# Attention scores of two layers on the whole TensorE array, with zero-padded keys and dummy products

**Profiler page.** The page is one execution under the profiler, slowest core; times in us unless marked ns, Lnnn a source line. Parts: engine busy times, 40 slices in busy tenths (PEclk is TensorE's granted clock), DMA queues, the critical chain, the costliest instruction groups (busy, mean ns, idle before and its releaser), DMA issues.

```text
span 1163.5 us, 14010 instructions
## 1 busy us (share of the span) xinstructions
PE 993.0 (85%) x5356; PEld 583.3 (50%) x5356; DVE 671.9 (58%) x1220; ACT 465.9 (40%) x670; POOL 375.9 (32%) x281
## 2 busy tenths in 40 slices
PE   5999989697777679999999987778999999998777
PEld 3445444344443344555545467645455544556764
DVE  5644554554546436666755647644766675555763
ACT  2333334434455134444444433313444444543341
POOL 3122111000001015555544542301555554354320
PEclk9567566758688789999999988988999999998899
DMA  5000000000200020000000004000000000000000
GB/s 204 1 1 1 1 1 1 1 1 1 72 28 1 1 64 1 1 1 1 1 1 1 1 1 136 1 0 1 1 1 1 1 1 1 1 1 1 1 1 18
DMA packets 11229, 15.99 MB, mean 14 GB/s; under 512 B 827, under 2 KB 9116, under 8 KB 11036
## 3 DMA queue, kind: packets, MB, share of 16 engines
q1 hardware_dynamic: 11164, 15.11, 4.0%
HBM read 14.58 MB, written 0.52 MB: 13 GB/s over the span
## 4 chain that ended last, share of the span: by engine, by line
PE 68%; DVE 22%; ACT 6%; issue 4%; DMA 0%; POOL 0%; DVEq 0%; ACTq 0%
PE st L914 10%; PE oacc L930 10%; PE work L871 5%; PE oacc L1152 4%; PE work L888 4%; PE oacc L1163 3%; DVE mneg L1586 3%; PE work L878 3%; PE oacc L951 3%; DVE mneg L1531 2%; PE work L1174 2%; PE oacc L1021 2%; PE work L1057 2%; PE work L1184 2%; PE work L1129 1%
## 5 line engine op out<-in xcount | busy, mean ns | idle before, releaser
L1586 DVE TENSOR_REDUCE mneg<-work 128x2 f32<-128x1024 f32 x128 | 156.0, 1222 | 99.3 <-PE work L888 99.1
L795 POOL TENSOR_TENSOR psum<-psum,probs 128x1024 f32<-128x1024 f32 x64 | 151.1, 2361 | 67.4 <-ACT probs L1277 64.4
L1277 ACT ACTIVATE probs<-st 128x1024 f32<-128x1024 f32 x128 | 131.0, 1023 | 104.3 <-PE st L914 104.3
L795 POOL TENSOR_TENSOR psum<-probs 128x1024 f32<-128x1024 f32 x32 | 76.1, 2377 | 200.2 <-ACT probs L1277 200.2
L930 PE MATMUL oacc<-probs,v 128*64 128x512 f32 x512 | 139.7, 624 | 0.0
L806 POOL TENSOR_TENSOR x_res<-x_res,rows 128x512 f32<-128x512 f32 x20 | 25.8, 1288 | 206.8 <-DVE z L1432 202.6
L1327 ACT ACTIVATE probs<-work 77x1024 f32<-77x1024 f32 (+4 forms) x67 | 53.3, 809 | 89.9 <-PE work L1129 83.6
L1531 DVE TENSOR_REDUCE mneg<-work 128x8 f32<-128x616 f32 (+4 forms) x59 | 47.7, 817 | 65.7 <-PE work L1106 43.6
L1582 DVE TENSOR_TENSOR lo<-work,hi 128x1024 fp32r<-128x1024 f32 x32 | 39.2, 1224 | 79.2 <-ACT hi L1338 79.0
L888 PE MATMUL work<-hi 64*128 64x512 f32 x256 | 65.0, 505 | 5.8 <-DVE lo L1582 4.1
L767 POOL TENSOR_SCALAR_AFFINE_SELECT probs<-probs 128x256 f32<-128x256 f32 x64 | 26.0, 409 | 132.1 <-ACT probs L1327 132.1
(11 more groups left out here) (223 smaller groups left out, 2018.0 us busy)
## 6 DMA issues: line engine op xcount, KB each, us to landing
wa<-wts_in SPq DMA_DIRECT2D x2, 832.0 KB, 6.3
wb<-wts_in SPq DMA_DIRECT2D x1, 1344.0 KB, 11.3
rows<-rows_in SPq DMA_DIRECT2D x1, 896.0 KB, 6.7
w_l3m<-wts_in SPq DMA_DIRECT2D x1, 768.0 KB, 12.6
w_l2m<-wts_in SPq DMA_DIRECT2D x1, 768.0 KB, 4.2
x_res<-x_in SPq DMA_DIRECT2D x2, 256.0 KB, 4.0
w_l2m<-wts_in SPq DMA_DIRECT2D x1, 512.0 KB, 8.6
wa<-l2saq SPq DMA_DIRECT2D x1, 512.0 KB, 3.5
```

The costliest lines, as they stand in the source:

```text
L795: pool.tensor_tensor(total, one, probs2[:, u], ALU.add).then_inc(pair_added, 1)
L1277: act.activation(probs2[:, u], st[:, :, :], ACT.Exp, scale=HB ** -0.5).then_inc(st2_taken, 1)
L1586: dve.tensor_reduce(mneg[:, u, 0:HB + 1:HB], w[:, :, :], AX.X, ALU.max, negate=True).then_inc(work_free[it.slot], 1)
```

**Timings so far.**

| what | value |
|---|---|
| time, median of 3 runs (lowest, highest) | 1168.38 us (1162.9, 1170.74) |
| the profiled execution's own time | 1165.25 us |
| its span | 1163.5 us |
| mean granted TensorE clock | 0.866 |
| TensorE busy | 993.0 us (85% of the span) |
| VectorE, ScalarE, GpSimd busy | 671.9, 465.9, 375.9 us |
| chain that ended last | TensorE 68%, VectorE 22%, ScalarE 6%, issue 4% |

**Task.**

```python
# layer 0 (self-attention, cross-attention, MLP); HD = 8, H = 16
h = _layernorm(x, ln1_w, ln1_b)
qkv = (h @ qkv_w + qkv_b).reshape(B, T, 3, H, HD)
q, k, v = [qkv[:, :, i].transpose(0, 2, 1, 3) for i in range(3)]
attn = jnp.einsum('bhtd,bhsd->bhts', q, k) * scale
attn = jnp.where(causal[None, None], neg, attn)
attn = jnp.where(tgt_mask[:, None, None, :], neg, attn)
attn = jax.nn.softmax(attn, axis=-1)
sa = jnp.einsum('bhts,bhsd->bhtd', attn, v).transpose(0, 2, 1, 3).reshape(B, T, C)
x = x + sa @ proj_w + proj_b
h = _layernorm(x, ln2_w, ln2_b)
q = (h @ q_w + q_b)...; k = (enc @ k_w + k_b)...; v = (enc @ v_w + v_b)...   # 77 keys
...  # same softmax attention with enc_mask, projection, residual, MLP with gelu
# layer 1: cross-attention to the same 77 keys, projection, layer norm, MLP
# layers 2 and 3: 16 heads of 64, self-attention, cross-attention, gated MLP
```

**Change tried.** The keys of a quad are written to a small tile `k4` and copied by four DMA transfers, one for each head, into a tile cleared beforehand (`kp4` for self-attention, `ks4` for cross-attention), where a head's 32 rows are filled and the other 96 are zero. ScalarE's copy (`spread_keys`) goes. Score and maximum products then contract over all 128 rows against the query tile of all four heads; in the maximum products several heads' keys share one product where they fit into 512 columns. The units of a self step go from 8 to 6: the query blocks that have few keys, and the key blocks that have few queries, take four heads at once. The order of a step's jobs is changed to fit. Ahead of the first score product of each cross-attention step, TensorE makes three products of 512 columns (`stay_warm`) into the slot that the scores then overwrite.

```diff
-        ms = ((0, 1), (2, 3), (4, 5), (6, 7)) if g + 1 < QSTEPS else ((), (0,), (1,), ())
+        ms = range(6) if g + 1 < QSTEPS else (0, None, 1, None, None, None)
 
         def extra(place):
             for job in beside.get(place, ()):
                 put(*job)
 
-        def gap(k, between=None):
-            m = ms[k]
-            most(g + 1, *m[:1])
-            score(g, 2 * k)
-            if between is not None:
-                between()
-            most(g + 1, *m[1:])
-            score(g, 2 * k + 1)
+        def gap(k):
+            if ms[k] is not None:
+                most(g + 1, ms[k])
+            score(g, k)
 
         gap(0)
+        gap(1)
         if not first:
             weigh(g - 1, QT - 1)
             divide(g - 1)
         extra("start")
-        gap(1)
+        gap(2)
+        if ahead:
+            query(g + 2)
+        gap(3)
         weigh(g, 0)
         if not first:
             project(g - 1)
         extra("mid")
-        gap(2, (lambda: query(g + 2)) if ahead else None)
+        gap(4)
         weigh(g, 1)
-        gap(3)
-        weigh(g, 2)
         if ahead:
             split(g + 2)
+        gap(5)
+        weigh(g, 2)
         turn(g + 1)
...
+SELF_UNITS = ((0, (0, 1)), (0, (2, 3)), (1, (0, 1)), (1, (2, 3)), (2, (0, 1, 2, 3)), (3, (0, 1, 2, 3)))
+MOST_UNITS = ((0, (0, 1, 2, 3)), (1, (0, 1, 2, 3)), (2, (0, 1)), (2, (2, 3)), (3, (0, 1)), (3, (2, 3)))
+
...
+            def spread_keys(sec, s):
+
+                i = keys_no(sec, s)
+                sp.wait_ge(k_split, i + 1)
+                if i == 0:
+                    sp.wait_ge(blank, 3)
+                if i == QSTEPS:
+                    sp.wait_ge(zeroed, ZEROED)
+                width = T if sec == 0 else B * SP_
+                home = kp4[:, s % 3] if sec == 0 else ks4[:, s]
+                for j in range(4):
+                    r = slice(j * ROWS, (j + 1) * ROWS)
+                    sp.dma_start(home[r, j, 0:width].bitcast(F32),
+                                 k4[r, i % 2, 0:width].bitcast(F32)).then_inc(keys_spread, 16)
+
+            for s in range(QSTEPS):
+                spread_keys(0, s)
+            for s in range(QUADS):
+                spread_keys(1, s)
...
+            for i in range(3):
+                pool.memset(kp4[:, i].bitcast(F32), 0.0).then_inc(blank, 1)
             pool.memset(ks4[:].bitcast(F32), 0.0).then_inc(zeroed, 1)
             pool.memset(vc4[:], 0.0).then_inc(zeroed, 1)
...
             def largest_quad(it, sec, s, u):
                 b, n = divmod(s, QUADS)
-                q4 = qk4[:, quad_no(sec, s) % 3]
+                q = q4[:, quad_no(sec, s) % 3]
                 if u == 0:
                     pe.wait_ge(split_done, quad_no(sec, s) + 1)
-                    if sec:
-                        pe.wait_ge(keys_spread, (sec - 1) * QUADS + min(s, QUADS - 1) + 1)
+                    pe.wait_ge(keys_spread, 64 * (keys_no(sec, s) + 1))
                 w = open_item(it)
                 if sec:
                     for i in range(2):
                         t = 2 * u + i
-                        mm = pe.matmul(w[:, i, 0:4 * SP_], q4[:, 0, t * P:(t + 1) * P], ks4[:, n, :, b * SP_:(b + 1) * SP_],
+                        mm = pe.matmul(w[:, i, 0:4 * SP_], q[:, t * P:(t + 1) * P], ks4[:, n, :, b * SP_:(b + 1) * SP_],
                                        start=True, stop=True)
-                else:
-                    t, hp = divmod(u, 2)
-                    keys = (t + 1) * P
-                    for h in range(2):
-                        j = 2 * hp + h
-                        r = slice(j * ROWS, (j + 1) * ROWS)
-                        pe.matmul(w[:, h, 0:keys], q4[r, 0, t * P:keys], q4[r, 1, 0:keys], start=True, stop=False,
-                                  skip_group_check=True, tile_position=(j * ROWS, 0))
-                    for h in range(2):
-                        mm = pe.matmul(w[:, h, t * P:keys], ident_r[:], after_q[:], start=False, stop=True,
-                                       skip_group_check=True)
+                    mm.then_inc(work_full, 1)
+                    return
+                t, heads = MOST_UNITS[u]
+                keys = (t + 1) * P
+                each = (4, 2, 1, 1)[t]
+                for i, j in enumerate(heads[::each]):
+                    pe.matmul(w[:, i, 0:each * keys], q[:, t * P:keys], kp4[:, s % 3, j:j + each, 0:keys], start=True, stop=False,
+                              skip_group_check=True)
+                for i in range(len(heads) // each):
+                    mm = pe.matmul(w[:, i, 0:each * keys].rearrange("p (h k) -> p h k", h=each)[..., t * P:keys], ident_r[:],
+                                   after_q[:].unsqueeze(1).to_broadcast([P, each, P]), start=False, stop=True,
+                                   skip_group_check=True)
                 mm.then_inc(work_full, 1)
 
             def turn_quad(it, sec, s):
-                for u in range(8 if sec == 0 else 2)[-3:]:
+                for u in range(6 if sec == 0 else 2)[-3:]:
                     taken(deep.item("AM", sec, s, u))
                 w = open_item(it)
                 for t in range(QT):
                     mm = pe.transpose(w[:, 0, t * P:(t + 1) * P], mneg4[:, t, :], ident[:])
                 mm.then_inc(work_full, 1)
 
+            def stay_warm(w, times):
+
+                for _ in range(times):
+                    pe.matmul(w[:, 0, :], ident_r[:], after_q[:].unsqueeze(1).to_broadcast([P, QT, P]),
+                              start=True, stop=True, skip_group_check=True)
+
             def score_quad(it, sec, s, u):
                 b, n = divmod(s, QUADS)
-                q4 = qk4[:, quad_no(sec, s) % 3]
+                q = q4[:, quad_no(sec, s) % 3]
+                w = open_item(it)
                 if u == 0:
+                    if sec:
+                        stay_warm(w, 3)
                     taken(deep.item("AT", sec, s))
-                w = open_item(it)
-                kt, hp = divmod(u, 2) if sec == 0 else (0, u)
-                for h in range(2):
-                    j = 2 * hp + h
-                    r = slice(j * ROWS, (j + 1) * ROWS)
-                    left = q4[r, 1, kt * P:(kt + 1) * P] if sec == 0 else ks4[r, n, j, b * SP_:b * SP_ + S]
-                    mm = pe.matmul(w[0:left.shape[1], h, kt * P:T], left, q4[r, 0, kt * P:T], start=True, stop=True,
-                                   skip_group_check=True, tile_position=(j * ROWS, 0))
+                kt, heads = score_unit(sec, u)
+                width = T - kt * P
+                for j in heads:
+                    bank, c = head_place(heads, j, width)
+                    c += kt * P if len(heads) == 2 else 0
+                    left = kp4[:, s % 3, j, kt * P:(kt + 1) * P] if sec == 0 else ks4[:, n, j, b * SP_:b * SP_ + S]
+                    mm = pe.matmul(w[0:left.shape[1], bank, c:c + width], left, q[:, kt * P:T], start=True, stop=True,
+                                   skip_group_check=True)
                 mm.then_inc(work_full, 1)
...
-            def spread_keys(sec, s):
-
-                act.wait_ge(split_done, deep.count("AS", sec, s))
-                act.wait_ge(zeroed, ZEROED)
-                for j in range(4):
-                    r = slice(j * ROWS, (j + 1) * ROWS)
-                    ins = act.activation(ks4[r, s, j, :], qk4[r, quad_no(sec, s) % 3, 1, 0:B * SP_].bitcast(F32), ACT.Copy)
-                ins.then_inc(keys_spread, 1)
-
...
                 cq, ck = COLS["nselq"], COLS["nselk"]
-                ins = dve.scalar_tensor_tensor(qk4[:, g % 3, 0, :], shalf[:, 0, :].bitcast(F32), cols[:, cq:cq + 1],
+                if sec == 0 or b == 0:
+                    i, width = keys_no(sec, s), T if sec == 0 else B * SP_
+                    if i >= 2:
+                        dve.wait_ge(keys_spread, 64 * (i - 1))
+                    dve.scalar_tensor_tensor(k4[:, i % 2, 0:width], shalf[:, 1, 0:width].bitcast(F32), cols[:, ck:ck + 1],
+                                             sfull[:, 1, 0:width], ALU.mult, ALU.add).then_inc(k_split, 1)
+                ins = dve.scalar_tensor_tensor(q4[:, g % 3, :], shalf[:, 0, :].bitcast(F32), cols[:, cq:cq + 1],
                                                sfull[:, 0, :], ALU.mult, ALU.add)
-                if sec == 0:
-                    ins = dve.scalar_tensor_tensor(qk4[:, g % 3, 1, :], shalf[:, 1, :].bitcast(F32), cols[:, ck:ck + 1],
-                                                   sfull[:, 1, :], ALU.mult, ALU.add)
-                elif b == 0:
-                    ins = dve.scalar_tensor_tensor(qk4[:, g % 3, 1, 0:B * SP_], shalf[:, 1, 0:B * SP_].bitcast(F32), cols[:, ck:ck + 1],
-                                                   sfull[:, 1, 0:B * SP_], ALU.mult, ALU.add)
                 ins.then_inc(split_done, 1)
```

More of the change, by code:

```diff
@@ L294, in quads_open @@
             put(*job)
-        most(g, *range(8 if g < QSTEPS else 2))
+        most(g, *range(6 if g < QSTEPS else 2))
```

(92 more changed lines are left out.)

**Estimate beforehand.** TensorE was taken to bound the self-attention steps, chains between engines the cross stretches. Minus 48 us (self steps), plus 8 (transfers), plus 2 (clearing), minus 24 (cross steps), less 6 for clock short of full: net minus 56, 1112 us, range 1070 to 1160.

**After the run.** The edit saved 3.1% of the run time.

The kernel takes 1129.65 us (median of 4 runs, 1127.1 to 1135.7) against 1166.87 us before (median of 4 runs, 1162.9 to 1170.74). The ratio is 0.9689, with a 95% interval of 0.9637 to 0.9741. The change makes the kernel 37 us faster.

A forecast was written before the change was run, and what follows sets the result against it.

The forecast's parts named there:

- That the clock would rise with whole-array products, and scores and maxima would cost about the same: Self-attention: if the clock rises nearly to full, score and maximum products together cost about what they do now.
- Losing the side-by-side running: Self-attention: former 32-row pairs run one after the other, 4.3 us a step at the lower clock, 2.1 at the upper.
- minus 6 us a step from the clock: Self-attention: work other than scores and maxima falls by some 6 us a step; eight steps, minus 48 us.
- plus 1 us for transfers: Self-attention: four key transfers shortly before their use add 1 us a step, 8 us in all.
- the 13 us a step that were to gain: Self-attention: weighing, head projection, query and key projections and transposes, about 13 us of a 22 us step.
- the first step that failed: Cross-attention, 16 steps: half of the full-clock gain of some 3 us each was counted, minus 24 us.
- The 3 us: Cross-attention: what a full clock would give in each of 16 steps, of which half was counted.
- the second step that failed: Start of the kernel: clearing more tiles takes longer, plus 2 us.
- The longer clearing: Start of the kernel: the added clearing was put at plus 2 us.
- The strongest way to the other side: Self-attention clock stays near 0.64, lost side-by-side running costs 34 us, transfers 8: about 1205 us; slower by over 1%: 0.14.

**Why the prediction was right in direction and too large.**

**The main cause of the 37 us.** With scores and maxima on all 128 rows, and jobs in the new order, TensorE does the self-attention steps of the first layer at a granted clock of 0.94 instead of 0.66: seven steps take 119.5 us instead of 154.1, with 101.4 us busy instead of 138.1. Products that the change leaves alone got faster with it; the same 224 weighing products take 21.9 us instead of 30.6. When 70% of the score and maximum columns went back to products on 32 rows, with order, units and transfers kept, the clock fell to 0.77 and the kernel took 1148.5 us instead of 1129.65: half of the gain gone.

The job order is about as large a part, and padding needs it. The earlier projection and split alone, on 32-row products, took 1151.2 us (15.4 us gained). With padded keys added to it, and units of two heads, the kernel took 1134.5 us (16.7 us more). With padded keys in the old order it took 1171.7 us, since TensorE stood still for the key transfers, up to 3.9 us at a time, and in the step looked at then ran 4.4 us at 0.50. The remaining 4.8 us to 1129.65 are the four-head units, and there the intervals of the two ratios overlap; the profiled executions agree with them, with 119.5 us for the seven steps instead of 125.1.

**That the clock would rise with whole-array products, and scores and maxima would cost about the same: right.** Losing the side-by-side running was estimated at 2.1 us a step at the upper level, and a pair of 512-column scores takes 0.63 us in sequence at that level against 0.79 us side by side at the lower; scores and maxima of seven steps took 51.3 us after 54.2. Busy time times clock went from 91 to 95 us over seven steps. The rows that the prediction read this from were weaker than it made them: the two projections of 1.13 us stand in a self step, those of 1.91 us in cross-attention, so they show the two levels and not what holds the lower one. The Trainium skill, "TensorE: Matmul & The Clock Gate", section "What's actually happening", says that the gate is set by how busy TensorE has been lately; this trace agrees with it only in part, since two cross steps of the kernel before were busy 18.31 of 20.10 us at 0.50, and the same steps with scores on 128 rows and without the dummy products 11.50 of 14.17 us at 0.99. What ran ahead differs too: in a self step of the kernel before, the clock came up to 1.00 behind 5.50 us in which only products on 128 rows ran, at 0.52, and it was 0.53 again behind 6.30 us in which 32-row products stood among them and TensorE was idle for 0.99 us.

**The self steps: the sum came out, partly by luck.** Foretold were minus 6 us a step from the clock and plus 1 us for transfers; a step went from 22.0 to 17.1 us. But the 13 us a step that were to gain, at the 0.64 that was read for the stretch, would fall by 4.7 us at full speed, and not by 6. And the sum gives the job order nothing, which by itself took a step of the kernel before from 22.0 to 20.6 us. Without it the transfers would have cost far more than 1 us: a step with padded keys in the old order took 22.8 us.

**The cross steps: the first step that failed.** Half of 3 us in each of 16 steps, 24 us, was counted; it was 8.5 us, and their clock went from 0.74 to 0.84. The 3 us are real, but only where the step does nothing else: two such steps went from 20.1 to 14.2 us, at 0.50 before and 0.96 after. Beside an MLP 14.32 us stayed 14.26, because the clock did not rise: it was 0.64 before and after. In the kernel after TensorE holds 71% of the chain that ended last there, and ran at 0.50 for 4.8 us when it came out of a wait for VectorE. Beside a layer norm 15.40 us stayed 15.41, at 0.60 and 0.70; half of that chain is TensorE, and most of the rest VectorE, its layer norm above all. And the opening of the second cross-attention lost 3.0 us (27.1 to 30.1): keys by transfer were in use 3.75 us after their split, and by ScalarE's copy 1.48 us after it, and those of the next quad 3.76 us instead of 1.49. The three dummy products ahead of each cross step's scores did nothing for it: without them the two free steps took 14.17 us, and the kernel 1125.6 us.

**The start: the second step that failed.** The longer clearing was put at 2 us; the first step ended 7.5 us later. GpSimd clears three more tiles from 3.19 us on, an operation of VectorE's layer norm lasts until the clearing as a whole is nearly over, and TensorE's first product starts at 15.94 instead of 10.69 us. Then it waits 4.24 us for the first keys and at 42.12 us another 3.72 us for those of the next step, which nothing hides. The runs without the three tiles ended the first step at 57.4 to 61.0 us, those with them at 63.3 to 67.5.

**The strongest way to the other side** was a clock that stays near 0.64, with 1205 us (its terms, 34 and 8 us on 1168.38, add up to 1210). It did not come in the change. A slower kernel did come in another way, by the transfers and the clock's fall behind them, when the order was put back.

What stays open: the last 2.4 us of difference lie in code that was not touched; whether the four-head units bring their 4.8 us; and what a higher clock alone would bring, since no run raised it without changing the products or their order.

**What to carry to other kernels.**

Read the granted clock beside the busy share: an engine that is 90% busy at 0.66 may be worth more work in another shape, because here products on one head's 32 rows ran side by side and still lost to padded products on all 128 rows, once the job order hid the key transfers. Price a new job order as a change of its own: here it was worth 15.4 of 37 us without any padding. A transfer put in place of an engine's copy needs work between it and its use; the same padded keys gave 1171.7 us or 1134.5 us by where the split stood. Dummy products are to be tested by leaving them out: here the kernel was no slower without them.

**What the runs showed of the hardware.**

TensorE went along at the lower level while it was busy nearly all the time: 18.31 of 20.10 us busy at 0.50 in two cross steps with scores on 32 rows, and 11.50 of 14.17 us busy at 0.99 in the same steps with scores on 128 rows and no dummies. Eight more 128-row products of 512 columns in each self step, between 32-row ones, left the clock at 0.68, against 0.66 without them.

Where 128-row products stand matters as well. With only the query and key projections moved right ahead of the weighing, the head projection and the values' projection, and the split of queries and keys earlier, a self step on 32-row products showed 10.60 us at 0.98, where the same step had shown 6.30 us at 1.00.

A VectorE operation on four elements a partition, which took 0.16 to 0.17 us elsewhere, took 6.33 us while GpSimd cleared tiles beside it, and ended about when the clearing of another tile did (11.56 and 11.53 us); the kernel before shows the same in small, 1.15 us. The Trainium skill, "SBUF — State Buffer", section "SBUF: two separate sides", describes a port pair that GpSimd and some VectorE operations lock for a whole instruction; the trace agrees with such a wait, but it went on past the end of one clearing (8.47 us) and of the next (10.59 us), and no run here took the clearing away beside an otherwise equal kernel to prove it.

A key transfer of 64 KB landed in 2.0 us, but four of them issued one behind the other kept the queue's engine 2.4 us and, in the old order, had the first use 3.95 us after the split.
